# Attention over pairs of heads: when the raw chunks of q and k are split, and how they lie in DRAM

**Profile.** One profiled execution on the slowest core, in us unless ns is written; L12 is line 12 of the kernel. 1 busy time (PEld: TensorE's weight loads), 2 busy tenths in 40 slices (PEclk: granted clock), 3 DMA queues, 4 the chain that ended last, 5 costly groups with the idle time before them and its releaser, 6 DMA issues. The chain is left out here.

```text
span 3891.3 us, 74012 instructions
## 1 busy us (share of the span) xinstructions
PE 3700.4 (95%) x24512; PEld 1498.1 (38%) x24512; DVE 1325.5 (34%) x2730; ACT 3144.5 (81%) x3643; POOL 333.8 (9%) x532
## 2 busy tenths in 40 slices
PE   8789999999999799999979999999999999999998
PEld 6522323232232487787832222222222222222222
DVE  2333333323233277777742112222122222212221
ACT  5579999999999412222159999999999999999998
POOL 4111212211111100000000000000000000000000
PEclk9889999999999899999989999999999999999999
DMA  5522222212121111111121001111011111111100
GB/s 202 168 86 57 63 67 62 64 52 58 52 58 38 35 56 57 49 62 51 41 69 38 25 25 49 46 36 40 22 39 49 36 35 37 39 34 39 36 19 22
DMA packets 197324, 205.67 MB, mean 53 GB/s; under 512 B 97032, under 2 KB 124176, under 8 KB 196880
## 3 DMA queue, kind: packets, MB, share of 16 engines
q1 hardware_dynamic: 194704, 193.05, 16.7%
q0 software_dynamic: 2304, 8.39, 0.6%
HBM read 140.50 MB, written 60.82 MB: 52 GB/s over the span
## 5 line engine op out<-in xcount | busy, mean ns | idle before, releaser
L970 ACT ACTIVATE prob<-ps 128x1024 f32<-128x1024 f32 (+2 forms) x3200 | 2888.1, 1235 | 117.5 <-PE ps L882 115.6
L899 PE MATMUL ps<-prob,v_keys 128*17 128x512 f32 (+2 forms) x13312 | 1687.3, 579 | 15.4 <-POOL prob L840 10.5
L882 PE MATMUL ps<-q_stack,k_stack 49*128 49x512 f32 (+3 forms) x6656 | 1340.5, 462 | 55.0 <-DVE k_stack L999 50.0
L882 PEld LDWEIGHTS ps<-q_stack,k_stack 49*128 49x128 f32 x6656 | 575.8, 185 | 1596.0 <-ACT prob L970 1458.5
L1040 DVE COPY o_sb<-ps 128x512 f32<-128x512 f32 x128 | 88.3, 690 | 1305.1 <-PE ps L899 1260.7
L899 PEld LDWEIGHTS ps<-prob,v_keys 128*17 128x17 f32 x13312 | 221.1, 95 | 409.7 <-issue 323.8
L840 POOL TENSOR_SCALAR_AFFINE_SELECT prob<-prob 128x256 f32<-128x256 f32 (+1 forms) x384 | 207.9, 543 | 937.0 <-ACT prob L970 936.9
L1006 DVE RECIPROCAL rs<-ps 128x16 f32<-128x16 f32 x128 | 32.9, 257 | 738.0 <-PE ps L908 738.0
L1486 DVE SCALAR_TENSOR_TENSOR x<-ps,comb,x 128x256 f32<-128x256 f32 x464 | 223.3, 481 | 31.8 <-PE ps L90 12.1
L90 PE MATMUL ps<-we_high,x1t_high 128*128 128x512 f32 x512 | 208.3, 407 | 7.5 <-DVE x L1486 7.5
L90 PE MATMUL ps<-we_low,x1t_high 128*128 128x512 f32 x512 | 202.6, 396 | 0.0
(11 more groups left out here) (123 smaller groups left out, 2149.3 us busy)
## 6 DMA issues: line engine op xcount, KB each, us to landing
raw_heads<-q_heads SPq DMA_DIRECT2D x768, 64.0 KB
raw_heads<-k_heads SPq DMA_DIRECT2D x768, 64.0 KB, 2.1
v_ones<-v SPq DMA_DIRECT2D x32, 544.0 KB, 3.0
v_keys<-v_ones SPq DMA_DIRECT2D x128, 136.0 KB, 2.4
q_heads<-head SPq DMA_DIRECT2D x32, 512.0 KB, 2.8
k_heads<-head SPq DMA_DIRECT2D x32, 512.0 KB, 2.8
xt_raw<-in_xt SPq DMA_DIRECT2D x16, 512.0 KB, 5.7
xr<-in_x SPq DMA_DIRECT2D x16, 512.0 KB, 3.8
```

Source lines behind the costliest of these rows:

```text
L882: last = nc.tensor.matmul(ps[:, sc + e, columns(n, pairs, pair)], kst[rows, pair, kb * P:(kb + 1) * P], qst[rows, pair, t * QT + w0:(t + 1 ...
L899: last = nc.tensor.matmul(ps[32 * j:32 * j + VW, 6 + t % 2, w0:QT], vt[:, kb, j, :], prob[:, u % NPR, j % 2, columns(n, units[u][1], j // 2)],
L970: nc.scalar.activation(to, of, ACT.Exp, scale=SCALE).then_inc(probs_ready, 1)
```

**Starting point.**

| what | value |
|---|---|
| time, median of 3 | 3893.0 us (3891.82 to 3893.89) |
| the profiled execution's own time | 3895.79 us |
| its span | 3891.3 us |
| TensorE busy | 3700.4 us (95%) |
| ScalarE busy | 3144.5 us (81%) |
| VectorE busy | 1325.5 us (34%) |
| DMA traffic | 205.67 MB, 53 GB/s in the mean |

**Task.**

```python
def attention1(X):                      # causal, projections q_w, k_w, v_w, o_w
    q, k, v = heads(X @ q_w.T), heads(X @ k_w.T), heads(X @ v_w.T)
    scores = where(causal, q @ k.T * 16 ** -0.5, -inf)
    return (softmax(scores) @ v) @ o_w.T

def ffn(x):                             # a second attention, without a mask, plus experts
    q, k, v = split(x @ W_qkv + b_qkv)
    att = softmax(q @ k.T / 4.0) @ v
    gate = softmax(x @ W_gate + b_gate)             # top 2 of 8 are kept
    combine = top_2(gate)
    moe = sum_e((x @ W_experts[e] + b_experts[e]) * combine[e])
    return att + moe

x = layernorm(X + attention1(X))
x = layernorm(x + ffn(x))
```

**Patch.** The heads of a pair now lie together in DRAM: a row of `q_heads` and `k_heads` holds both heads' 512 numbers, one after the other (the columns of the weights are reordered for it on the host). Three copies of a chunk come in one transfer instead of three. Before the first round each slot's clearing is waited for by its own count. The places of the splits are computed otherwise: none falls from two quads before a query chunk's last quad to its normalisation, and in the causal attention splits are at least two quads apart. By the formulas of the code the causal splits were after quads 7, 20, 25, 32, 32, 42, 42, 42 of a round, and are now after 7, 20, 25, 32, 34, 47, 49, 51, where 40 is quad 0 of the next round. In the full attention their places stay, and only two chunks trade slots. Each chunk's two instructions are counted by its own semaphore instead of one for all.

```diff
-        self.qs = nc.dram_tensor("q_heads", [NT, B, H, DK, QT], F32).ap()
-        self.ks = nc.dram_tensor("k_heads", [NT, B, H, DK, QT], F32).ap()
-        self.ms = nc.dram_tensor("minus_shift", [B, H, S], F32).ap()
+        self.qs = nc.dram_tensor("q_heads", [NT, B, P, G // 2, QT], F32).ap()
+        self.ks = nc.dram_tensor("k_heads", [NT, B, P, G // 2, QT], F32).ap()
+        self.ms = nc.dram_tensor("minus_shift", [B, HM, G // 2, S], F32).ap()
...
-            to = dst[t, bass.ds(r, 1), :, :, :].rearrange("b (m h) i s -> (b h i) m s", m=2)
+            to = dst[t, bass.ds(r, 1), :, :, :].rearrange("b h m s -> (b h) m s")
...
-    def split_at(n):
-        for t in range(NT):
-            if n + 1 == last_quad[t]:
-                n += 1
-            if last_quad[t] <= n < turned_at[t]:
-                n = turned_at[t]
-        return n
...
-    chunks = sorted(freed, key=lambda x: (split_at(freed[x]), needed[x]))
+    chunks = sorted(freed, key=lambda x: (freed[x], needed[x]))
+    split_at = {}
+    for x in chunks:
+        n = max([freed[x]] + [m + 2 for m in split_at.values() if causal])
+        for start, end in sorted((last_quad[t] + w * NQ, turned_at[t] + w * NQ) for t in range(NT) for w in range(2)):
+            if start - 2 <= n < end:
+                n = end
+        split_at[x] = n
...
-                src = heads_f[kind][e, c, bass.ds(r, 1), :, :, :].rearrange("o i p s -> (o i) p s")
-                for n in range(COPIES):
-                    sp.dma_start(raw[base + n * DK:base + (n + 1) * DK, slot[x], :, :], src).then_inc(raw_loaded[x], 16)
+                src = heads_f[kind][e, c, bass.ds(r, 1), :, :].to_broadcast([COPIES, DK, G // 2 * QT])
+                sp.dma_start(raw[base:base + ROWS, slot[x], :, :].rearrange("r p s -> r (p s)"), src).then_inc(raw_loaded[x], 16)
...
-                        sp.wait_ge(raw_cleared, NRAW)
+                        sp.wait_ge(raw_cleared, [y for y in at_first if chunks.index(y) < NRAW].index(x) + 1)
...
-                for x in range(NRAW):
-                    nc.vector.memset(raw[:, x, :, :], 0.0).then_inc(raw_cleared, 1)
+                for x in at_first:
+                    if chunks.index(x) < NRAW:
+                        nc.vector.memset(raw[:, slot[x], :, :], 0.0).then_inc(raw_cleared, 1)
...
-                        for j, x in enumerate(chunks):
-                            if n == split_at(freed[x]) and not final:
+                        for x in chunks:
+                            if n == split_at[x] and not final:
                                 dve.wait_ge(scores_ready, at(r, NU, of_quad[freed[x]][-1] + 1))
-                                split_raw(r + 1, x, j + 1)
+                                split_raw(r + 1, x)
+                            elif n + NQ == split_at[x] >= NQ + EARLY and not first:
+                                dve.wait_ge(scores_ready, at(r - 1, NU, of_quad[freed[x]][-1] + 1))
+                                split_raw(r, x)
```

More of the change, by code:

```diff
@@ L375, in sp_store_shift @@
         for m in range(2):
-            to = k.ms[bass.ds(r, 1), m * HM:(m + 1) * HM, :].rearrange("b h s -> (b h) s")
+            to = k.ms[bass.ds(r, 1), :, m, :].rearrange("b h s -> (b h) s")
             sp.dma_start(to, self.mshift[32 * m:32 * m + HM, :].bitcast(F32)).then_inc(self.stored_shift, 16)
@@ L557, in row_max, with heads @@
         ND = 2
-        qs_f = k.qs.rearrange("t b h i s -> (b h) i t s")
-        ks_f = k.ks.rearrange("t b h i s -> (b h) i t s")
-        ms_f = k.ms.rearrange("b h (n p) -> (b h) n p", p=P)
+        qs_f = k.qs.rearrange("t b (h i) m s -> m (b h) i t s", i=DK)
+        ks_f = k.ks.rearrange("t b (h i) m s -> m (b h) i t s", i=DK)
+        ms_f = k.ms.rearrange("b h m (n p) -> m (b h) n p", p=P)
+        def heads(engine):
+            with rounds(k, engine, R // 2) as i:
+                for m in range(2):
+                    yield i, m, 2 * i + m
         def taken(engine):
@@ L573, in _ @@
                     sp.sem_inc(stored, 16)
-                    with rounds(k, mybir.EngineType.SP, R) as r:
+                    for i, m, r in heads(mybir.EngineType.SP):
                         alone(sp, k)
@@ L578, in _ @@
                         for dst, src in ((qst, qs_f), (kst, ks_f)):
-                            of = src[bass.ds(r, 1), :, :, :].rearrange("h i t s -> (h i) t s")
+                            of = src[m, bass.ds(i, 1), :, :, :].rearrange("h i t s -> (h i) t s")
                             sp.dma_start(dst[:, :].rearrange("i (t s) -> i t s", s=QT), of).then_inc(loaded, 16)
@@ L582, in _ @@
                         sp.wait_ge(step, at(r, 2, 2))
-                        sp.dma_start(ms_f[bass.ds(r, 1), :, :].rearrange("h n p -> (h n) p"), row[:, :].bitcast(F32)).then_inc(stored, 16)
+                        sp.dma_start(ms_f[m, bass.ds(i, 1), :, :].rearrange("h n p -> (h n) p"), row[:, :].bitcast(F32)).then_inc(stored, 16)
                     sp.wait_ge(stored, 16 * (R + 1))
@@ L590, in _ @@
                     pe.sem_inc(turned, 1)
-                    with rounds(k, mybir.EngineType.PE, R) as r:
+                    for i, m, r in heads(mybir.EngineType.PE):
                         pe.wait_ge(loaded, at(r, 16 * ND, 16 * ND))
@@ L613, in _ @@
                     dve.wait_ge(masks, 16)
-                    with rounds(k, mybir.EngineType.DVE, R) as r:
+                    for i, m, r in heads(mybir.EngineType.DVE):
                         for n in range(NQ):
@@ L706, in attend @@
     NX = len(chunks)
-    assert NX == 2 * NRAW and all(split_at(freed[x]) + 6 < NQ + needed[x] for x in chunks)
+    assert causal or max(split_at.values()) < NQ + EARLY
+    assert NX == 2 * NRAW and all(split_at[x] + 6 < NQ + needed[x] for x in chunks)
     assert all(at_first.index(chunks[j]) < at_first.index(chunks[j + NRAW]) for j in range(NRAW))
@@ L725, in attend @@
         raw_loaded = {x: sem(f"{x[0]}_loaded{x[1]}") for x in chunks}
-        half_split = sem("half_split")
         ready = {x: sem(f"{x[0]}_ready{x[1]}") for x in chunks}
@@ L762, in load_v @@
             sp.dma_start(vt[:, c * SUB:(c + 1) * SUB, :, :].rearrange("p n j e -> p n (j e)"), src).then_inc(v_loaded[c], 16)
-        heads_f = {x: h.rearrange("t b (g p e) i s -> e t (b g) i p s", p=G // 2, e=2) for x, h in (("q", k.qs), ("k", k.ks))}
-        ms_f = k.ms.rearrange("b (g p e) s -> e (b g) p s", p=G // 2, e=2)
-        NXD = {"q": 2 * COPIES + 2, "k": 2 * COPIES}
+        heads_f = {x: h.rearrange("t b (g e i) p s -> e t (b g) i (p s)", e=2, i=DK) for x, h in (("q", k.qs), ("k", k.ks))}
+        ms_f = k.ms.rearrange("b (g e) p s -> e (b g) p s", e=2)
+        NXD = {"q": 4, "k": 2}
         OSTEPS = 3 if layer == 2 else 2
@@ L779, in _ @@
                     if j < NRAW:
-                        sp.wait_ge(raw_cleared, NRAW)
+                        sp.wait_ge(raw_cleared, [y for y in at_first if chunks.index(y) < NRAW].index(x) + 1)
                     else:
-                        sp.wait_ge(ready[chunks[j - NRAW]], at(0, 1, 1))
+                        sp.wait_ge(ready[chunks[j - NRAW]], at(0, 2, 2))
                     load_raw(sp, 0, x)
@@ L796, in load_round @@
                         before = j - NRAW if j >= NRAW else j + NRAW
-                        events.append((split_at(freed[chunks[before]]) - (NQ if before > j else 0), 1, j))
+                        events.append((split_at[chunks[before]] - (NQ if before > j else 0), 1, j))
                     if piece is not None:
@@ L809, in load_round @@
                             if n >= NRAW:
-                                sp.wait_ge(ready[chunks[n - NRAW]], at(r, 1, 1))
+                                sp.wait_ge(ready[chunks[n - NRAW]], at(r, 2, 2))
                             else:
-                                sp.wait_ge(ready[chunks[n + NRAW]], at(last, 1, 1))
+                                sp.wait_ge(ready[chunks[n + NRAW]], at(last, 2, 2))
                             load_raw(sp, r, chunks[n])
@@ L874, in scores @@
                     if n == first_quad[t] and u == of_quad[n][0]:
-                        pe.wait_ge(ready["q", t], at(r, 1, 1))
+                        pe.wait_ge(ready["q", t], at(r, 2, 2))
                     if n == first_of_chunk[kb // SUB] and u == of_quad[n][0]:
-                        pe.wait_ge(ready["k", kb // SUB], at(r, 1, 1))
+                        pe.wait_ge(ready["k", kb // SUB], at(r, 2, 2))
                     sc = 2 * ((turn * NU + u) % NSC)
@@ L978, in _, with split_raw @@
             def _(dve):
-                for x in range(NRAW):
-                    nc.vector.memset(raw[:, x, :, :], 0.0).then_inc(raw_cleared, 1)
+                for x in at_first:
+                    if chunks.index(x) < NRAW:
+                        nc.vector.memset(raw[:, slot[x], :, :], 0.0).then_inc(raw_cleared, 1)
                 for x in chunks:
-                    dve.sem_inc(ready[x], 1)
-                dve.sem_inc(half_split, NX)
```

(35 more changed lines are left out.)

**Forecast.** TensorE was taken to bound the causal attention, ScalarE close behind, both stopping when VectorE is late. Terms: 3893 - 32 (round turns) - 10 (starts) - 5 (later loads) = 3846 us, range 3827 to 3868 us.

**Effect.** Run time stayed within half a per cent, down by 0.41%.

The changed kernel takes 3878.77 us (median of 6, 3875.11 to 3881.29) against 3893.44 us before: a ratio of 0.9959, with an interval of 0.9946 to 0.9972. It is faster by 14.7 us, and the forecast was 3846 us with a range from 3827 to 3868 us. The size was wrong.

A forecast was written before the change was run, and what follows sets the result against it.

The forecast's parts named there:

- The sign: Whole kernel: faster by over 0.2% at chance 0.91, within 0.2% at 0.05, slower by over 0.2% at 0.04.
- The wait at the turn of a round: Causal round turns: output copy no longer queued behind three splits; 2.1 of 2.3 us gained at fifteen turns, 32 us.
- The starts: Start of each attention: first scores about 5 us earlier, twice, 10 us; later loads of first causal round, 5 us.
- The strongest way to the other side: Start of each of 32 rounds: late three-copy transfer makes splits hold TensorE some 2 us, giving about 3910 us.
- second term: Start of each attention: one clearing before the first load and fewer issues bring first scores 5 us earlier, twice: 10 us.
- The full attention's rounds as they were: Full attention's rounds: no change in time, since the splits keep their places there.

**Why the prediction was wrong in size.**

The sign was right and the size was not: 14.7 us were gained where 47 us were forecast. The main cause is the shape of one transfer. Three copies of a chunk were fetched by a single transfer whose outermost dimension is the repetition of 3, and it ran on 3 of the 16 DMA engines (0.19 of 16 busy, 77 GB/s). The two starts, where nothing else hides a load, became 13.4 and 19.2 us longer than before, and with three separate transfers put back they were 16.5 and 16.9 us shorter again. With the same transfer and its 16 rows outermost the kernel took 3833.5 us instead of 3878.8, and with the three separate transfers 3847.7 us.

By terms, the causal rounds gained 54.5 us where 32 were forecast (22.5 more), the starts lost 32.6 us where a gain of 15 was forecast (47.6 worse), and 7.2 us came in before the first clearings, where nothing was forecast. Together that is 32.3 us, and the time is 32.8 us above the forecast. The 3833.5 us with the rows outermost lie inside the forecast range, but even with such a transfer the agreement would have been partly luck, since the rounds' term was too small by 22.5 us.

- **The wait at the turn of a round: right mechanism, too small.** The forecast was that the output copy no longer stands behind three splits, worth 2.1 us at each of 15 turns, 32 us in all. The moved places alone, put into the kernel before, cut a round from 67.80 to 64.05 us, and between the first and the last output copy of the causal attention 54.3 us went (1072.2 to 1017.9). The idle time was rightly read: 14 of the 15 turns have a wait of 2.4 to 2.5 us and one has 1.1 us. What was missed is the clock, a term put at nothing. In the kernel before, TensorE's granted clock fell to half, mostly for 3.41 us, 12 times between about 297 and 1181 us. Eleven of these stretches begin at a turn of a round, during TensorE's wait or within 2 us of its end; one has no such wait before it, and four turns have no stretch. The three rounds without one took 65.9 to 66.4 us, those with one mostly 67.9 us. So the wait is worth 66.1 - 64.05 = 2.1 us, as forecast, and the clock about 1.8 us more in the rounds that have such a stretch. In all four kernels with the new places both the waits at the turns and the stretches are gone, and with the old places put back into the changed kernel both return. No run takes the one away without the other. The row of the kernel before for the stretch from 497 to 565 us, a clock of 0.97, shows it.
- **The starts: wrong sign.** The forecast was 10 us saved by issuing fewer and earlier loads, and 5 us more from later loads. The issues did come earlier: with three transfers kept, the first exponential came 12.5 us after the first clearing instead of 15.8 us. The step that failed was to count a transfer by its issue alone. The three small transfers took 1.29 us to issue, and with them and a load of v beside them the DMA share was 0.53 in the start of the kernel before, 8.5 of 16 engines, at 146 GB/s; the one large took 0.86 us to issue and then moved 192 KB at 77 GB/s, which is an estimate of 2.5 us for each, one behind the other. The first attention needs 4 of them before its first scores, with other loads between. The term was -15 us and measured +32.6 us. With the rows outermost it was -15.3 us (30.6 and 43.2 us instead of 40.2 and 48.9), almost the number forecast. The first exponential then came 4.7 us sooner in each attention, where 5 was forecast, and the wait of 9.1 us in the first round fell to 4.7 us, where 5 us less was forecast, so the saving of issues and clearings was rightly sized. The sum agrees in part by luck: the 5.9 us that the chunks' new order costs (below) lie in it too.
- **The strongest way to the other side: right culprit, wrong place.** It said that the one transfer lands late and holds TensorE at the start of each of 32 rounds. Within the rounds it held nothing: they take 64.04 us with it, 64.10 us with three transfers and 64.05 us with the rows outermost, and TensorE waits for no split from 260 to 1230 us and from 2030 to 3830 us with the one transfer of the change. It held TensorE at the two starts alone, but there for more than the whole second term.
- **The full attention's rounds as they were: right.** They were forecast to stay, and took 1849.3 us before and 1849.7 us after, from first to last output copy. But the two chunks that trade slots were passed over: in the kernel before with the new places alone its start took 5.9 us more (54.8 instead of 48.9 us), where a load of q comes between two loads of k.
- **Not foreseen: the first clearings come later.** VectorE stands idle before the first clearing for 5.74 us instead of 3.29 in the first attention, and for 6.45 instead of 2.36 us in the second, at the branch around the code for the rows' maxima, which is skipped in these runs. With the new places alone this does not come (3.27 and 2.38 us); in the kernels with the new layout it does, also with faster loads (5.71 and 5.91 us with the rows outermost, 6.18 and 6.04 us with three transfers). The layout doubles the body of that skipped loop, because each head of a pair is written out. That this is the cause was not isolated.

**What to carry to other kernels.**

A transfer that repeats its source should have its long dimension outermost and the repetition inside it; the bytes, packets and issues are the same, and here it was worth 45 us of 3879. A saved issue is only a gain if the transfer still uses as many engines, and what hides in steady rounds shows at a start, where the next instruction waits for the load. And where a stall of two microseconds recurs, look at the granted clock in the stretch behind it before pricing it: the half-speed stretches after it cost nearly as much here as the wait itself.

**What was not expected of the hardware.**

- A transfer with a leading repetition of 3 kept 3.0 of 16 DMA engines busy at 77 GB/s; the same bytes with 16 rows leading reached 186 GB/s over a stretch of 5 us, of which 157 GB/s were such loads and the rest mostly a load of v.
- Idle waits of about 2.4 us of TensorE, once a round, were mostly followed by 3.41 us at half clock. One such stretch lengthened a round by 1.5 to 2 us. The waits and the stretches went together.
- GpSimd's mask became slower although nothing of it changed: the 128x256 form took 492 ns in the mean before and 582 ns after the change (from 300 to 1200 us), and TensorE's waits for it grew from 10.5 to 21.1 us between 185 and 1300 us. With the old places in the changed kernel it was 491 ns, so it comes with the places, which now put more splits of VectorE beside masks. The records tell which instruction it is. Masks of this form that overlap no split took 406 ns before and 409 ns after in the mean, and those that overlap only the first instruction of a split (`TENSOR_SCALAR`, 9 in the two traces) 406 to 408 ns. Those that overlap the second (`SCALAR_TENSOR_TENSOR`) took up to 1404 and 1412 ns; there were 37 of them before and 75 after. That second instruction reads two operands in SBUF, the raw chunk and its own first result. The Trainium skill says in "SBUF — State Buffer", section "SBUF: two separate sides", that VectorE and GpSimd share a pair of ports under an exclusive lock, which an instruction holds to its end, and that a VectorE instruction with two SBUF inputs takes part in it against a GpSimd instruction that reads SBUF. The trace agrees, as only masks beside the instruction with two SBUF inputs were longer, but no run isolates the port.
